# Combine weights of the expert stages: one stacked product in place of two, and no products of zeros

## The chip, the cores and the metric

The kernel runs on one core of one Trainium2 chip. The metric is the device time of one execution in microseconds. The kernel before took 1758.44 us in the median of three runs (1757.82 to 1759.22). Its profiled execution took 1742.47 us, of which the span from the first to the last instruction is 1740.7 us.

## The reference

The program applies eight sublayers in turn to `x` of 8 x 56 tokens of width 256, four of attention over a context and four feed-forward ones, each as `x = x + f(layernorm(x))`. The change touches the code of two of them, which are mixtures of experts. The first has 16 experts of 176 hidden units of which each token uses 4, and a shared expert of 704 units behind a sigmoid gate:

```python
router_logits = x @ gate_w.T
routing_probs = softmax(router_logits)
topk_w, topk_idx = top_k(routing_probs, K)
topk_w = topk_w / topk_w.sum(axis=-1, keepdims=True)
combine = (one_hot(topk_idx, E) * topk_w[..., None]).sum(1)
shared = _silu_mul(x @ shared_gate_up.T, SI) @ shared_down.T
shared = shared * sigmoid(x @ shared_gate_vec.T)
# for every expert e:
h = _silu_mul(x @ w_gu.T, I)
acc = acc + h @ w_d.T * cw[:, None]      # cw = combine[:, e]
return shared + sparse
```

The second has 8 experts of 512 units, of which each token uses 2, and a shared expert of 512 units without a gate. Everything is float32.

## The kernel before, in words

The stages follow each other with a barrier between them: window attention, lookup feed-forward, memory attention, `moe_1`, linear attention, quantised feed-forward, full attention, `moe_3`. `moe_1` and `moe_3` are two calls of one function, `moe`.

`moe` does not go expert by expert. The hidden units of all experts and of the shared one are laid end to end and cut into tiles of 128: 28 tiles in `moe_1`, 36 in `moe_3`. For each tile one transfer of 448 KB brings a pack of 128 rows x 896 columns: the gate and up weights (512 columns), the down weights (256), and 128 columns of ones and zeros that say to which expert each of the 128 hidden units belongs. Four packs are resident (`SLOTS`).

Every product of float32 operands is made of three products of rounded ones: ScalarE rounds an operand to fp32r (`hi`), VectorE subtracts (`lo`), and TensorE adds hi x hi, hi x lo and lo x hi in PSUM. `split_weights` does this for the packs and `hidden` and `gated` for the hidden units.

TensorE does three things for a tile:

- `up(n)`: 12 products of 448 columns, x times the gate and the up weights. It waits for the split weights and, from the third tile on, for ScalarE's silu and VectorE's product of two tiles before, which free its PSUM banks.
- `owner(n)`: spreads the combine weights over the tile. The stationary operand is the block of ones and zeros, the moving one the combine weights turned to [experts + 1, tokens]; the result in PSUM bank 6 has, for each hidden unit and token, the weight of its expert. The weights are split too, into `comb_hi` and `comb_lo`, each of 17 partitions in `moe_1` and 9 in `moe_3`, so this is two products of 448 columns that contract over 17 or 9 rows. It waits until VectorE has read the bank for the tile before (`scaled`). In `moe_1` every tile has an owner product; in `moe_3`, where an expert is exactly four tiles long, every fourth has.
- `down(n-1)`: 12 products of 256 columns, which add the hidden units of the tile before times the down weights to PSUM banks 0 and 1. It waits for `hid_lo`.

VectorE does for each tile: silu times up (`m_prod`), times the owner's bank (`m_hid`), the low part of the weights of tile n+2 (`m_w_lo`), the low part of the hidden units (`m_hid_lo`). ScalarE: silu (`m_gate_silu`), the high part of the weights (`m_w_hi`), the high part of the hidden units (`m_hid_hi`). The order on each engine is that in which the code is written; nothing is reordered by a planner.

At the start of a stage come the normalisation, the router's product, softmax and ranking on VectorE, `up` of tiles 0 and 1, and then two products of a row of zeros with a row of zeros (line 2321), 128 x 512 each, which write 0 to PSUM banks 0 and 1, since all products of `down` there are made with `start=False`. After `up(2)` four transposes turn the combine weights (line 2326), ScalarE copies them out as `comb_hi` (line 2381) and VectorE makes `comb_lo` (line 2458).

Line 2294 is a product of `up`, 2303 one of `owner`, 2311 one of `down`.

Of the kernel before, what the change touches and what calls it, by code (L numbers as in the profile page):

```python
# [18 lines left out]
F32 = mybir.dt.float32  # L19
# [9 lines left out]
P = 128  # L29
B, S, D = 8, 56, 256  # L30
SP = 64
PAIRS = B // 2
T = B * SP
TOK = B * S
# [142 lines left out]
def unpad(cols):  # L177

    return cols.rearrange("p (b s) -> p b s", b=B)[:, :, 0:S]


def packed(cols):

    return cols.rearrange("p (b s) -> p b s", b=B)
# [610 lines left out]
F32R = mybir.dt.float32r  # L795


def split(x, y):

    (x_hi, x_lo), (y_hi, y_lo) = x, y  # L800
    return (x_hi, y_hi), (x_hi, y_lo), (x_lo, y_hi)
# [1385 lines left out]

PACK = 4 * P + D + P
SLOTS = 4


def moe(core, tag, experts, top_k, tiles, shared_gate, per_owner):
# [11 lines left out]
    nc, dram, ps = core.nc, core.dram, core.psum  # L2204
    k_ln = core.new_norm()
    dve0 = core.dve_n
    ne = experts + 1
    nl = experts + int(shared_gate)
    ctx = ExitStack()
    with ctx:  # L2210
        def sb(name, shape, dt=F32):
            return ctx.enter_context(nc.sbuf_tensor(tag + name, shape, dt))
        w_gate = sb("gate", [P, DC, nl])
        w = sb("w", [P, SLOTS, PACK])
        before = sb("before", [P, experts, experts])
        zero = sb("zero", [1, 512])
        gate_silu = sb("gate_silu", [P, 2, TOK])
        prod = sb("prod", [P, 2, TOK])
        hid = sb("hid", [P, 2, T])
# [1 line left out]
        x_lo = sb("x_lo", [P, DC, T], F32R)  # L2221
        w_hi = sb("w_hi", [P, SLOTS, PACK], F32R)
        w_lo = sb("w_lo", [P, SLOTS, 4 * P + D], F32R)
        hid_hi = sb("hid_hi", [P, 2, T], F32R)
        hid_lo = sb("hid_lo", [P, 2, T], F32R)
        comb_hi = sb("comb_hi", [ne, T], F32R)
        comb_lo = sb("comb_lo", [ne, T], F32R)
        top = sb("top", [P, PAIRS])
        logit = sb("logit", [P, PAIRS, nl])
        prob = sb("prob", [P, PAIRS, experts])  # L2230
# [19 lines left out]
        def split(x, y):  # L2250

            (x_h, x_l), (y_h, y_l) = x, y
            return (x_h, y_h), (x_h, y_l), (x_l, y_h)
# [20 lines left out]
        def _(pe):  # L2274
# [3 lines left out]
            for t in range(PAIRS):  # L2278
                for c in range(DC):
                    ins = pe.matmul(ps[:, 7, t * nl:(t + 1) * nl], core.xn_cols[:, c, t * P:(t + 1) * P],  # L2280
                                    w_gate[:, c, :], start=(c == 0), stop=(c == DC - 1))
# [16 lines left out]
            def owner(n, s, first=False):  # L2298

                if not first:  # L2300
                    pe.wait_ge(scaled, n)
                for m, part in enumerate((comb_hi, comb_lo)):
                    ins = pe.matmul(packed(ps[:, 6, 0:TOK]), w_hi[0:ne, s, 4 * P + D:], unpad(part[:, :]),  # L2303
                                    start=(m == 0), stop=(m == 1))
                ins.then_inc(owner_mm, 1)

            def down(n, s):
                pe.wait_ge(hid_lo_ready, n + 1)
                for t in range(PAIRS):
                    for h, wt in split((hid_hi, hid_lo), (w_hi, w_lo)):  # L2310
                        ins = pe.matmul(ps[:, t // 2, (t % 2) * D:(t % 2 + 1) * D],  # L2311
                                        h[:, s % 2, t * P:(t + 1) * P], wt[:, s, 4 * P:4 * P + D],
                                        start=False, stop=False, skip_group_check=True)
                ins.then_inc(down_mm, 1)

            pe.wait_ge(x_lo_ready, DC)
            up(0, 0, first=True)
            up(1, 1, first=True)
            pe.wait_ge(cleared, 1)
            for a in range(2):  # L2320
                pe.matmul(ps[:, a, :], zero[0:1, 0:P], zero[0:1, :], start=True, stop=True,  # L2321
                          skip_group_check=True)
            up(2, 2)
            pe.wait_ge(combined, 1)
            for t in range(PAIRS):
                ins = pe.transpose(ps[0:ne, 7, t * P:(t + 1) * P], combine[:, t, :], core.ident[:, :])  # L2326
# [4 lines left out]
            for n in range(1, SLOTS):  # L2331
                if n % per_owner == 0:
                    owner(n, n)
                down(n - 1, n - 1)
            with pe.Fori(1, turns) as i:
                for s in range(SLOTS):
                    n = i * SLOTS + s
# [7 lines left out]
        def _(act):  # L2345
# [32 lines left out]
            silu(1, 1, first=True)  # L2378
            split_weights(3, 0, 3)
            act.wait_ge(comb_turned, 1)  # L2380
            act.copy(comb_hi[:, :], ps[0:ne, 7, :]).then_inc(comb_hi_ready, 1)
            for n in range(SLOTS):
                if n >= 2:
                    silu(n, n)
# [2 lines left out]
            with act.Fori(1, turns - 1) as i:  # L2387
                for s in range(SLOTS):
                    n = i * SLOTS + s
# [9 lines left out]
        @block.vector  # L2399
        def _(dve):  # L2400
            link = InOrder(dve, core.dve_step, dve0)
            dve.memset(zero[:, :], 0.0).then_inc(cleared, 1)
            core.ln_vector(dve, link, k_ln)
            link(dve.memset(hid[:, :, :], 0.0))

# [45 lines left out]
            else:  # L2451
# [3 lines left out]
                              ALU.mult).then_inc(combined, 1)  # L2455
            split_weights(3, 3)
            dve.wait_ge(comb_hi_ready, 1)
            dve.tensor_tensor(comb_lo[:, :], ps[0:ne, 7, :], comb_hi[:, :].bitcast(F32),
                              ALU.subtract).then_inc(comb_lo_ready, 1)

            def gated(n, i, s, more=True, early=False):
# [54 lines left out]
def layouts(a):  # L2516
# [66 lines left out]
    def pack(gate, up, down, owner, tiles, experts):  # L2583

        pad = tiles * P - len(gate)
        gate, up, down = (np.pad(w, ((0, pad), (0, 0))) for w in (gate, up, down))
        one = np.zeros((P, tiles * P), np.float32)
        one[owner, np.arange(len(owner))] = 1.0
        up_in = np.stack([gate, up]).reshape(2, tiles, P, DC, P).transpose(1, 4, 0, 3, 2)
        return np.concatenate([up_in.reshape(tiles, P, 4 * P), down.reshape(tiles, P, D),  # L2590
                               one.reshape(P, tiles, P).transpose(1, 0, 2)], 2)
# [60 lines left out]
```

## Time and profile before

| | |
|---|---|
| median of three runs | 1758.44 us |
| profiled execution | 1742.47 us |
| its span | 1740.7 us |
| TensorE matmul busy | 1534.3 us, 88% |
| VectorE busy | 1020.5 us, 59% |
| ScalarE busy | 707.9 us, 41% |
| mean granted TensorE clock | 0.944 of full |
| the stage `moe_1` | about 619 to 771 us |
| the stage `moe_3` | about 1565 to 1740.7 us |

The profile names an instruction by its line in the kernel and gives its start and its length. The shown length of a product includes its way through the array, so the products overlap on the page; what one costs TensorE is read from the distance between the starts of two in a row. A granted clock of 1.00 is 2.4 GHz, of 0.50 it is 1.2 GHz.

### The profile page before, as it was taken

How to read it: one execution, taken by the hardware profiler on the slowest of the kernel's cores; microseconds unless marked ns; L12 is line 12 of the kernel's file. 1: busy time of each engine (PE TensorE's matmuls, PEld its weight loads, DVE VectorE, ACT ScalarE, POOL GpSimd, SP SyncE). 2: the span in 40 equal slices, each digit the busy share in tenths (PEclk: the TensorE clock that was granted, in tenths of full speed). 3: DMA queues.
4: the chain of work that ended last, by engine and by line, in shares of the span. 5: the costliest groups of instructions: out<-in, count | busy, mean ns of one | idle time of the engine just before them, and what ended most of it. 6: DMA issues, size and time to landing. Idle time of an engine off the chain costs nothing. (4 is left out here: it accounts for less than half of the span.)

```text
span 1740.7 us, 29569 instructions
## 1 busy us (share of the span) xinstructions
PE 1534.3 (88%) x11206; PEld 1276.1 (73%) x11206; DVE 1020.5 (59%) x1500; ACT 707.9 (41%) x1261; POOL 196.1 (11%) x210
## 2 busy tenths in 40 slices
PE   5776779898979979977658999999999999998998
PEld 3454557686766768865547899999899999767997
DVE  5554456666887775544556555555556555336665
ACT  2343124454534444423133444544445444324443
POOL 3330003000069700000000000000000000000000
PEclk9998889999998989988878999999999999998999
DMA  5120153211020023310041010101100120023331
GB/s 166 50 58 0 49 178 135 94 40 75 35 107 2 1 89 106 95 35 1 0 143 60 9 63 36 37 36 72 38 37 36 62 69 2 7 67 118 116 106 53
DMA packets 27787, 108.12 MB, mean 62 GB/s; under 512 B 5670, under 2 KB 7846, under 8 KB 23142
## 3 DMA queue, kind: packets, MB, share of 16 engines
q1 hardware_dynamic: 24486, 98.24, 16.6%
q0 software_dynamic: 2624, 7.77, 1.5%
q8 instruction: 84, 1.38, 0.3%
q10 hardware_dynamic: 560, 0.46, 0.1%
q14 instruction: 33, 0.27, 0.0%
HBM read 106.00 MB, written 0.46 MB: 61 GB/s over the span
## 5 line engine op out<-in xcount | busy, mean ns | idle before, releaser
L1871 PE MATMUL psum<-a_r_hi,a_p_store 125*128 125x256 f32 x1344 | 259.9, 279 | 3.7 <-issue 3.0
L1871 PEld LDWEIGHTS psum<-a_r_hi,a_p_store 125*128 125x128 f32 x1344 | 215.9, 188 | 10.6 <-issue 3.6
L2019 ACT CAST a_p_store<-psum 125x512 fp32r<-125x512 f32 x168 | 98.5, 586 | 290.8 <-PE psum L1887 290.7
L2145 DVE TENSOR_TENSOR a_p_store<-psum,a_p_store 125x512 fp32r<-125x512 f32 x168 | 116.2, 691 | 163.5 <-ACT a_p_store L2019 163.5
L1871 PE MATMUL psum<-a_r_lo,a_p_store 125*128 125x256 f32 x672 | 186.4, 277 | 0.0
L1102 ACT ACTIVATE c_feat<-psum 125x512 f32<-125x512 f32 x192 | 99.2, 604 | 93.1 <-PE psum L1000 93.1
L1848 PE MATMUL psum<-a_t_hi,a_q_hi 128*128 128x500 f32 x336 | 131.7, 448 | 3.0 <-issue 3.0
L1213 DVE SCALAR_TENSOR_TENSOR c_w_all<-c_feat,c_mask_now,c_w_all 125x1024 f32<-125x1024 f32 x88 | 116.9, 1328 | 28.4 <-ACT c_feat L1102 26.2
L1871 PEld LDWEIGHTS psum<-a_r_lo,a_p_store 125*128 125x128 f32 x672 | 126.8, 189 | 6.2
L2123 DVE TENSOR_REDUCE a_neg_max<-psum 128x1 f32<-128x1500 f32 x56 | 96.4, 1721 | 30.1 <-DVE a_inv L2137 20.7
L1848 PE MATMUL psum<-a_t_lo,a_q_hi 128*128 128x500 f32 x336 | 104.7, 393 | 0.0
L1848 PE MATMUL psum<-a_t_hi,a_q_lo 128*128 128x500 f32 x336 | 104.1, 391 | 0.0
L1887 PE MATMUL psum<-ident,a_prob 128*125 128x128 f32 x672 | 101.9, 273 | 1.4 <-DVE a_p_store L2145 1.0
L2294 PE MATMUL psum<-m_x_hi,m_w_hi 128*128 128x448 f32 x256 | 96.8, 378 | 0.0
L2294 PE MATMUL psum<-m_x_lo,m_w_hi 128*128 128x448 f32 x256 | 96.3, 376 | 0.0
L2294 PE MATMUL psum<-m_x_hi,m_w_lo 128*128 128x448 f32 x256 | 96.0, 375 | 0.0
L2415 DVE TENSOR_TENSOR m_prod<-m_gate_silu,psum 128x448 f32<-128x448 f32 x64 | 39.6, 621 | 94.5 <-ACT m_gate_silu L2369 94.4
L1887 PEld LDWEIGHTS psum<-ident,a_prob 128*125 128x125 f32 x672 | 88.2, 187 | 3.0 <-issue 2.9
L1798 POOL COPY a_q_tile<-a_q_all 128x256 f32 x56 | 27.4, 491 | 554.1 <-DVE a_q_lo L2117 490.8
L2002 ACT ACTIVATE a_prob<-psum,a_neg_max 128x1500 f32<-128x1500 f32 x56 | 85.2, 1521 | 8.7 <-DVE a_neg_max L2123 8.7
L2311 PE MATMUL psum<-m_w_hi,m_hid_hi 128*128 128x256 f32 x256 | 77.0, 301 | 5.9 <-DVE m_hid_lo L2471 5.9
L2369 ACT ACTIVATE m_gate_silu<-psum 128x448 f32<-128x448 f32 x64 | 34.8, 543 | 112.0 <-PE psum L2294 112.0
(344 smaller groups left out, 3595.2 us busy)
## 6 DMA issues: line engine op xcount, KB each, us to landing
m_w<-in_m_pack SPq DMA_DIRECT2D x64, 448.0 KB, 3.3
c_ctx_t<-in_ctx_t SPq DMA_DIRECT2D x8, 1500.0 KB, 6.3
c_ctx_r<-in_ctx_r SPq DMA_DIRECT2D x8, 1500.0 KB
a_raw<-in_ctx_t SPq DMA_DIRECT2D x8, 1500.0 KB
a_raw<-in_ctx_r SPq DMA_DIRECT2D x8, 1500.0 KB
a_w<-in_a_w SPq DMA_DIRECT2D x32, 256.0 KB, 2.7
w_o<-in_w_o SPq DMA_DIRECT2D x1, 2048.0 KB, 15.1
f_w<-in_f_w SPq DMA_DIRECT2D x2, 1024.0 KB, 6.0
```

Source lines behind the costliest of these rows:

```text
L1102: act.activation(feat[:, u % 2, x, h, :], ps[0:KP, bank_of(u, 2 * x + h), :], ACT.Relu) \
L1213: dve.scalar_tensor_tensor(feat_sum[:, :, :], feat[:, u % 2, x, :, :], mask_now[:, t + x:t + x + 1], feat_sum[:, :, :], ALU.mult, ALU.add) ...
L1848: ins = pe.matmul(ps[:, 3 * (x % 2) + k, 0:KN], q[:, x % 2, c, :], t[:, b, c, k * KN:(k + 1) * KN], start=(m == 0), stop=(m == len(product ...
L1871: ins = pe.matmul(ps[:, 7, 0:D], p[:, t, :], v[:, t, :], start=(t == 0 and m == 0), stop=(t == KT - 1 and m == 2))
L1887: ins = pe.transpose(ps[0:KP, 6, y * P:(y + 1) * P], prob[:, x % 2, t * KP:(t + 1) * KP], core.ident[:, :])
L2002: act.activation(prob[:, x % 2, :].rearrange("p (k n) -> p k n", k=3), ps[:, 3 * (x % 2):3 * (x % 2) + 3, 0:KN], ACT.Exp, bias=neg_max[:, ...
L2019: act.copy(p_hi[:, 4 * u:4 * u + 4, :].rearrange("p t n -> p (t n)"), ps[0:KP, 6, :]).then_inc(p_hi_ready, 1)
L2123: dve.tensor_reduce(neg_max[:, x % 2:x % 2 + 1], ps[:, 3 * (x % 2):3 * (x % 2) + 3, 0:KN], AXIS.XY, ALU.max, negate=True).then_inc(maxed, 1)
L2145: dve.tensor_tensor(p_lo[:, p4, :].rearrange("p t n -> p (t n)"), ps[0:KP, 6, :], p_hi[:, p4, :].rearrange("p t n -> p (t n)").bitcast(F32 ...
L2294: ins = pe.matmul(packed(ps[:, 2 + 2 * k + s % 2, 0:TOK]), wt[:, s, at], tok(xt, c), start=(c == 0 and m == 0), stop=(c == DC - 1 and m == 2))
L2311: ins = pe.matmul(ps[:, t // 2, (t % 2) * D:(t % 2 + 1) * D], h[:, s % 2, t * P:(t + 1) * P], wt[:, s, 4 * P:4 * P + D], start=False, stop ...
L2415: dve.tensor_tensor(prod[:, s % 2, :], gate_silu[:, s % 2, :], ps[:, 4 + s % 2, 0:TOK], ALU.mult).then_inc(product, 1)
```

## The change

`comb_hi` and `comb_lo` become one tile `comb` of 128 partitions. It is set to zero at the start of the stage. ScalarE writes the high part to partitions 0 to `ne` - 1 (`ne` is 17 or 9), VectorE the low part to those from 32 on. The block of ones and zeros, which is made on the host, gets the same ones a second time 32 rows lower. One product over all 128 partitions then adds the two parts. The products of zeros and the row `zero` go; the first product of each PSUM bank in `down(0)` has `start=True`. ScalarE waits for the setting to zero before it writes `comb`.

```diff
+LO_ROW = 32
-        zero = sb("zero", [1, 512])
-        comb_hi = sb("comb_hi", [ne, T], F32R)
-        comb_lo = sb("comb_lo", [ne, T], F32R)
+        comb = sb("comb", [P, T], F32R)
...
-                for m, part in enumerate((comb_hi, comb_lo)):
-                    ins = pe.matmul(packed(ps[:, 6, 0:TOK]), w_hi[0:ne, s, 4 * P + D:], unpad(part[:, :]),
-                                    start=(m == 0), stop=(m == 1))
-                ins.then_inc(owner_mm, 1)
-
-            def down(n, s):
+                pe.matmul(packed(ps[:, 6, 0:TOK]), w_hi[:, s, 4 * P + D:], unpad(comb[:, :]),
+                          start=True, stop=True).then_inc(owner_mm, 1)
+
+            def down(n, s, first=False):
                 pe.wait_ge(hid_lo_ready, n + 1)
                 for t in range(PAIRS):
-                    for h, wt in split((hid_hi, hid_lo), (w_hi, w_lo)):
+                    for m, (h, wt) in enumerate(split((hid_hi, hid_lo), (w_hi, w_lo))):
                         ins = pe.matmul(ps[:, t // 2, (t % 2) * D:(t % 2 + 1) * D],
                                         h[:, s % 2, t * P:(t + 1) * P], wt[:, s, 4 * P:4 * P + D],
-                                        start=False, stop=False, skip_group_check=True)
+                                        start=(first and t % 2 == 0 and m == 0), stop=False,
+                                        skip_group_check=True)
...
-            pe.wait_ge(cleared, 1)
-            for a in range(2):
-                pe.matmul(ps[:, a, :], zero[0:1, 0:P], zero[0:1, :], start=True, stop=True,
-                          skip_group_check=True)
...
-                down(n - 1, n - 1)
+                down(n - 1, n - 1, first=(n == 1))
...
             act.wait_ge(comb_turned, 1)
-            act.copy(comb_hi[:, :], ps[0:ne, 7, :]).then_inc(comb_hi_ready, 1)
+            act.wait_ge(cleared, 1)
+            act.copy(comb[0:ne, :], ps[0:ne, 7, :]).then_inc(comb_hi_ready, 1)
...
-            dve.memset(zero[:, :], 0.0).then_inc(cleared, 1)
+            dve.memset(comb[:, :].bitcast(F32), 0.0).then_inc(cleared, 1)
...
-            dve.tensor_tensor(comb_lo[:, :], ps[0:ne, 7, :], comb_hi[:, :].bitcast(F32),
+            dve.tensor_tensor(comb[LO_ROW:LO_ROW + ne, :], ps[0:ne, 7, :], comb[0:ne, :].bitcast(F32),
                               ALU.subtract).then_inc(comb_lo_ready, 1)
...
+        one[LO_ROW + owner, np.arange(len(owner))] = 1.0
```

TensorE's row at the place of the products of zeros in `moe_1`, between `up(1)` and `up(2)`, before:

```order
L2294 MATMUL psum<-m_x_lo,m_w_hi 128x448
L2294 MATMUL psum<-m_x_hi,m_w_lo 128x448
L2321 MATMUL psum<-m_zero 128x512 [waits m1_cleared]
L2321 MATMUL psum<-m_zero 128x512
L2294 MATMUL psum<-m_x_hi,m_w_hi 128x448 [waits m1_product,m1_silued,m1_w_lo_ready]
```

The same place with the change (line 2293 is now the product of `up`):

```order
L2293 MATMUL psum<-m_x_lo,m_w_hi 128x448
L2293 MATMUL psum<-m_x_hi,m_w_lo 128x448
L2293 MATMUL psum<-m_x_hi,m_w_hi 128x448 [waits m1_product,m1_silued,m1_w_lo_ready]
L2293 MATMUL psum<-m_x_lo,m_w_hi 128x448
L2293 MATMUL psum<-m_x_hi,m_w_lo 128x448
```

`up(2)` follows `up(1)` directly, with the same three waits.

TensorE's row from the last product of `up(3)` over the first two owners to the first products of `down(0)`, before:

```order
L2294 MATMUL psum<-m_x_hi,m_w_lo 128x448
L2303 MATMUL psum<-m_comb_hi,m_w_hi 128x448 [waits m1_comb_lo_ready]
L2303 MATMUL psum<-m_comb_lo,m_w_hi 128x448
L2303 MATMUL psum<-m_comb_hi,m_w_hi 128x448 [waits m1_scaled]
L2303 MATMUL psum<-m_comb_lo,m_w_hi 128x448
L2311 MATMUL psum<-m_w_hi,m_hid_hi 128x256 [waits m1_hid_lo_ready]
L2311 MATMUL psum<-m_w_lo,m_hid_hi 128x256
```

And with the change (2301 is the owner's line, 2308 that of `down`):

```order
L2293 MATMUL psum<-m_x_hi,m_w_lo 128x448
L2301 MATMUL psum<-m_comb,m_w_hi 128x448 [waits m1_comb_lo_ready]
L2301 MATMUL psum<-m_comb,m_w_hi 128x448 [waits m1_scaled]
L2308 MATMUL psum<-m_w_hi,m_hid_hi 128x256 [waits m1_hid_lo_ready]
L2308 MATMUL psum<-m_w_lo,m_hid_hi 128x256
```

One product stands for each owner where two stood; the waits and everything around are where they were. VectorE and ScalarE have the same instructions in the same order as before, with other tiles as operands.

## Rows read from the trace of the kernel before

**Rows 1.** The page, busy time by engine over the span.

```profile
PE 1534.3 (88%) x11206; PEld 1276.1 (73%) x11206; DVE 1020.5 (59%) x1500; ACT 707.9 (41%) x1261; POOL 196.1 (11%) x210
```

**Rows 2.** Windows: us, busy time by engine (count), PE clock, DMA share, GB/s.

```profile
631.32:635.80 4.48, 4.48 (x13) 3.96 (x12) 4.38 (x5) 3.36 (x5) 0.00 (x0) 0.50 0.78 276
654.00:764.00 110.00, 110.00 (x611) 91.60 (x610) 62.76 (x93) 45.39 (x69) 0.00 (x0) 1.00 0.26 83
1604.00:1730.00 126.00, 126.00 (x755) 115.13 (x754) 82.68 (x122) 59.66 (x92) 0.00 (x0) 1.00 0.31 95
```

**Rows 3.** Timeline, PE in moe_3: start us, length us, engine, line, instruction.

```profile
1678.08 0.37 PE L2294 MATMUL psum<-m_x_hi,m_w_hi 128*128 128x448 f32 x1
...
1680.35 0.36 PE L2294 MATMUL psum<-m_x_hi,m_w_lo 128*128 128x448 f32 x1
1680.55 0.28 PE L2311 MATMUL psum<-m_w_hi,m_hid_hi 128*128 128x256 f32 x1
...
1681.98 0.37 PE L2294 MATMUL psum<-m_x_hi,m_w_hi 128*128 128x448 f32 x1
...
1686.67 0.37 PE L2294 MATMUL psum<-m_x_hi,m_w_hi 128*128 128x448 f32 x1
...
1690.58 0.37 PE L2294 MATMUL psum<-m_x_hi,m_w_hi 128*128 128x448 f32 x1
```

**Rows 4.** Timeline, PE in moe_1 around one owner, and the next owner.

```profile
656.38 0.36 PE L2294 MATMUL psum<-m_x_hi,m_w_lo 128*128 128x448 f32 x1
656.67 0.46 PE L2303 MATMUL psum<-m_comb_hi,m_w_hi 17*128 17x448 f32 x1
656.97 0.36 PE L2303 MATMUL psum<-m_comb_lo,m_w_hi 17*128 17x448 f32 x1
657.26 0.39 PE L2311 MATMUL psum<-m_w_hi,m_hid_hi 128*128 128x256 f32 x1
657.48 0.28 PE L2311 MATMUL psum<-m_w_lo,m_hid_hi 128*128 128x256 f32 x1
...
661.36 0.46 PE L2303 MATMUL psum<-m_comb_hi,m_w_hi 17*128 17x448 f32 x1
```

**Rows 5.** Line 2303: count, durations ns min/median/max, first and last start, forms.

```profile
L2303 PE MATMUL psum<-m_comb_hi,m_w_hi x37: 462/462/466, 645.2 to 1717.4; 17*128 17x448 f32 x28, 9*128 9x448 f32 x9
```

**Rows 6.** Timeline, the last tile of moe_1.

```profile
768.00 0.39 PE L2311 MATMUL psum<-m_w_hi,m_hid_hi 128*128 128x256 f32 x1 [1.10 <-DVE m_hid_lo L2471]
```

**Rows 7.** Timeline of moe_1, the products of zeros and VectorE beside them.

```profile
637.47 0.36 PE L2294 MATMUL psum<-m_x_hi,m_w_lo 128*128 128x448 f32 x1
637.76 1.98 PE L2321 MATMUL psum<-m_zero 1*128 1x512 f32 x4
...
638.14 1.15 DVE L2415 TENSOR_TENSOR m_prod<-m_gate_silu,psum 128x448 f32<-128x448 f32 x2
...
639.67 0.47 PE L2294 MATMUL psum<-m_x_hi,m_w_hi 128*128 128x448 f32 x1
```

**Rows 8.** Timeline of moe_3, the weights of tile 3 and the start of up(3).

```profile
1585.81 0.95 DVE L2409 TENSOR_TENSOR m_w_lo<-m_w,m_w_hi 128x768 fp32r<-128x768 f32 x1
...
1588.29 0.45 PE L2294 MATMUL psum<-m_x_hi,m_w_hi 128*128 128x448 f32 x1
```

**Rows 9.** Timeline of moe_1, from up(3) over owner(0) to down(2).

```profile
644.89 0.36 PE L2294 MATMUL psum<-m_x_hi,m_w_lo 128*128 128x448 f32 x1
...
645.48 0.36 PE L2303 MATMUL psum<-m_comb_lo,m_w_hi 17*128 17x448 f32 x1
645.95 0.62 DVE L2466 TENSOR_TENSOR m_hid<-m_prod,psum 128x448 f32<-128x448 f32 x1 [1.82 <-PE psum L2303]
...
651.82 0.69 DVE L2471 TENSOR_TENSOR m_hid_lo<-m_hid,m_hid_hi 128x512 fp32r<-128x512 f32 x1
...
652.57 0.39 PE L2311 MATMUL psum<-m_w_hi,m_hid_hi 128*128 128x256 f32 x1
```

**Rows 10.** Timeline, VectorE setting a tile to zero in moe_1.

```profile
624.56 0.91 DVE L2404 MEMSET m_hid<- 128x1024 f32 x1 [0.16 <-issue]
```

## The prediction

> **What bounds the kernel now.** I began with the page: TensorE is the busiest engine, 88% of the span [rows 1]. That share is a mean over eight stages, so I then asked for windows of the two stages that the change touches. Between 654 and 764 us in `moe_1` and between 1604 and 1730 us in `moe_3` TensorE is busy for every microsecond, at a granted clock of 1.00 (2.4 GHz), VectorE for 57 and 66% of it and ScalarE for 41 and 47% [rows 2]. So in the steady part of both stages the end comes earlier by exactly what TensorE no longer has to do, as long as nobody else becomes late.
>
> What an owner costs TensorE is to be read from the timeline, not from the lengths of its two products, since these overlap with their neighbours. In `moe_3` three tiles of four have no owner. The tile from 1686.67 to 1690.58 has none and takes 3.91 us; the one from 1681.98 to 1686.67 has one and takes 4.69 us [rows 3]. The difference, 0.78 us, is the price of one owner. `moe_1` has one in every tile and the same period, 656.67 to 661.36, 4.69 us [rows 4].
>
> **Where the 0.78 us sits.** A product of `up` (448 columns, 128 rows) follows the last after (1680.55 - 1678.08) / 12 = 0.206 us [rows 3]. Two owner products of the same 448 columns should cost 0.41 us; the remaining 0.37 us are stalls. They are seen in the starts: last `up` to first owner 0.29, first to second owner 0.30, second owner to `down` 0.29, first to second `down` 0.22 us [rows 4], where 0.206 three times and 0.119 (12 products of `down` in 1681.98 - 1680.55 = 1.43 us) would be the ordinary distances [rows 3]. The excess is 0.08 + 0.09 + 0.08 + 0.10 = 0.36 us. Is it the owner's wait on a semaphore, or that its operands have 17 or 9 rows where its neighbours have 128? The step from `up` to `down` in a tile without an owner also carries a wait (`hid_lo`), and passes at 0.20 us, 1680.35 to 1680.55 [rows 3]. So a wait that is already satisfied costs nothing, and I put the excess down to the change between few rows and 128 rows, once on the way in and once on the way out. The new product has 128 rows like its neighbours, so I take both stalls as gone.
>
> In the trace the steps into and out of the few-row products cost 0.36 us beyond the streaming [rows 3, 4]. The Trainium skill ("TensorEngine Tiling (Array Packing)", Key Properties) says that a change of the tiling mode, not just of the tile, drains TensorE. By that rule too the stalls go. The Trainium skill ("TensorE: Matmul & The Clock Gate", Step-by-step: what each phase is for) also says that the time of a weight load scales with the columns and that the row count does not matter; by this alone only one product's streaming would go, as in rival A below.
>
> **Steady owners.** New cost of an owner: one product, 0.206 us. Saved: 0.78 - 0.206 = 0.575 us. Line 2303 ran its first product 37 times, 28 of 17 rows and 9 of 9 rows [rows 5]: 28 owners in `moe_1`, 9 in `moe_3`. In `moe_1` the first four fall into the start of the stage, and the last one does not count: `down(27)` waits 1.10 us for `hid_lo` at the end [rows 6], a chain that starts at the end of `up(27)` and not at the owner. That leaves 23. In `moe_3` the first falls into the start, 8 remain. 31 x 0.575 = 17.8 us. Bounds: 31 x 0.206 = 6.4 us, if only one product's streaming goes, and 31 x 0.78 = 24.2 us, if the new one cost nothing at all. I take 17.8, since both bounding distances are shown at 128 rows.
>
> Who is late next? In `moe_3` three tiles in a row pass at 3.91 us each without idle time on TensorE [rows 2, 3], and VectorE, ScalarE and the transfer of 448 KB keep up. In `moe_1` the period will be 3.91 + 0.206 = 4.12 us, longer than that, with the same work on the other engines. So nothing new is late, cost 0.
>
> **The products of zeros.** From the last product of `up(1)` at 637.47 to `up(2)` at 639.67 it is 2.20 us [rows 7]; without them it could be 0.2, so up to 2.0 us per stage. But `up(2)` also waits for `m_prod` of tile 0. In `moe_1` VectorE starts the two `m_prod` only at 638.14; one takes about 0.62 (two overlap to 1.15) and ends at 638.76, and `up(2)` can start at 638.80. Saved: 639.67 - 638.80 = 0.87 us. Nobody else is in the way of that.
>
> In `moe_3` the ranking is small and `m_prod` early, so `up(2)` can come the full 2.0 us earlier, but the next cover is close: `up(3)` needs `m_w_lo` of tile 3, which ends at 1585.81 + 0.95 = 1586.76. TensorE would be there at 1588.29 - 2.0 = 1586.3. It starts at about 1586.81 and saves 1588.29 - 1586.81 = 1.48 us [rows 8]. Together 2.35 us, bounds 0 (if another condition holds `up(3)`) and 4.0 us.
>
> **The first owner.** Here TensorE is not the limit: `hid`, `hid_hi`, `hid_lo` of tile 0 have to be made before `down(0)`. From the last `up(3)` at 644.89 to `m_hid` at 645.95 it is 1.06 us [rows 9]. With one product it is 0.206 to the owner and then 645.95 - 645.48 = 0.47 us from the start of the last owner product to `m_hid`, 0.68 us in all. Saved: 0.38 us in each stage, 0.77 together. Owners 1 to 3 of `moe_1` I cost at nothing: `down(2)` starts at 652.57, right behind `hid_lo` at 651.82 + 0.69 = 652.51 [rows 9], so VectorE's chain sets it and passes on only the 0.38 us. If that cover were thinner than it looks, up to 3 x 0.575 = 1.7 us more would come.
>
> **The rest.** Setting `comb` to zero writes 512 values in each of 128 partitions where the row of zeros had 512 in one. 128 x 1024 took 0.91 us [rows 10], so this takes about 0.46; the old one took between nothing and that. It stands ahead of the normalisation, on the path: 0 to 0.5 us a stage, 0 to 1.0 in all. The length per partition is the same, so I take 0. ScalarE's new wait is for a tile that was set to zero ahead of the normalisation, long before: 0. The `start` bits and the second set of ones (same transfer of 448 KB) change no length: 0.
>
> **The sum.** 17.8 + 0.87 + 1.48 + 0.77 = 20.9, say 21 us. The profiled execution goes from 1742.47 to about 1721.5 us. The median of the runs is 16 us above the profiled execution (1758.44); what this is made of the trace doesn't show, and I assume it stays. Forecast: 1758.44 - 21 = 1737.4 us, 1.2% faster. A difference of 0.2% (3.5 us) is about what can be told from no change here.
>
> **Rivals.**
>
> A. The stalls stay, because they belong to the owner's place or its waits and not to its rows. Then an owner saves its second product alone: 31 x 0.206 = 6.4, plus 2.35 for the zeros, plus about 0.4 at the two first owners: 9.1 us, 1749.3 us. Against it: the step with a wait but without a change of rows, which passes at 0.20 us. For it: no product of 448 columns with a wait and 128 rows right after `up` is seen in a tile. Chance 0.10.
>
> B. The hidden units' chain takes the place of TensorE in `moe_1`. Say each `down` then waited 0.3 us for `hid_lo`: 31 x 0.3 = 9.3 us come back, 1746.7 us. Against it: `moe_3` runs the same chain at 3.91 us. Chance 0.03.
>
> C. Slower than before: TensorE's clock. With the products of zeros gone TensorE stands idle for about 1.1 us at the start of `moe_1`, and all stages behind it start at another moment. If this left the steady part at 1.2 GHz for a while, a tile would cost more: 12 products of `up` took 4.48 us at clock 0.50 [rows 2] and 2.47 at 1.00, a factor of 1.81, so 3.91 becomes 7.1 us, 3.2 more. At seven tiles of 64 the gain is gone; at eight, 25.6 - 21 = 4.6 us above before, 1763 us. Against it: both steady stretches show 1.00 from end to end, and the change leaves fewer gaps there. Chance 0.03.
>
> D. More than forecast: the first owners of `moe_1` count in full and a stretch at half clock between the stages goes, 5 to 8 us more, 1731 us. Chance 0.04.
>
> That the change does not do what it says I exclude: the order shows one product per owner and none of zeros.
>
> **How the numbers follow.** The forecast has 0.80, A 0.10, D 0.04, B 0.03, C 0.03. The forecast's own spread is 1733 to 1742: +-2 for the zeros and first owners, +-3 for stretches of half clock elsewhere that shift. For 8 in 10 I take 1730 to 1746, which also takes in D and leaves A, B and C out. Everything but C is more than 0.2% faster: faster 0.95; for a mixture of A and C within 0.2% 0.02; slower 0.03.
>
> **What would show it.** In the profile after: in `moe_1` an owner's start to the next 4.12 us; from the last `up` to the owner 0.21, from it to `down` 0.21, then 0.12 us. In `moe_3` the tile with an owner 4.12, without 3.91 us. No idle time of TensorE in the steady part. `moe_1` shorter by 23 x 0.575 + 0.87 + 0.38 = 14.5 us, `moe_3` by 8 x 0.575 + 1.48 + 0.38 = 6.5 us, all other stages as long as before. Wrong would be: 0.3 us steps around the owner (A), waits of `down` for `m_hid_lo` in the steady part (B), a clock under 1.00 there (C), or a change in stages that the diff doesn't touch.

## The result and the profile after

The changed kernel takes 1729.25 us in the median of four runs (1726.21 to 1729.78), the kernel before 1758.16 us in the same number (1757.82 to 1759.22). The ratio is 0.983, with a 95% interval from 0.981 to 0.985: 1.7% or 28.9 us faster. The forecast was 1737.4 us, 21 us faster, with a range from 1730 to 1746 us. The direction is right, the gain is larger than forecast, and the time is 0.75 us below the range. The profiled execution of the changed kernel took 1728.86 us with a span of 1727.1 us, against 1742.47 and 1740.7 us: there the gain is only 13.6 us. So the two ways of looking at it, 28.9 and 13.6 us, stand on either side of the 21 us, and this is what the experiments had to explain. Three of the 59 timed executions of the kernel before that stand beside the experiments, one of them of 4005.13 us, ran in a slower state and are left out of the medians and ratios below.

First the steady part of `moe_1` after the change, which answers to [rows 4]. The timeline of TensorE (start us, length us, engine, line, instruction):

```profile
693.41 0.36 PE L2293 MATMUL psum<-m_x_hi,m_w_lo 128*128 128x448 f32 x1
693.61 0.37 PE L2301 MATMUL psum<-m_comb,m_w_hi 128*128 128x448 f32 x1
693.82 0.28 PE L2308 MATMUL psum<-m_w_hi,m_hid_hi 128*128 128x256 f32 x1
693.94 0.28 PE L2308 MATMUL psum<-m_w_lo,m_hid_hi 128*128 128x256 f32 x1
...
697.66 0.36 PE L2301 MATMUL psum<-m_comb,m_w_hi 128*128 128x448 f32 x1
```

From the last `up` to the owner it is 0.20 us (0.29 before), from the owner to `down` 0.21 and to the second `down` 0.12 (0.22 before). Owner to owner is 4.05 us here and 4.11 in the next tile, in turn, on average 4.08, where it was 4.69. The same two stretches as in [rows 2], by windows (us, busy time by engine and count, PE clock, DMA share, GB/s):

```profile
658.00:755.00 97.00, 97.00 (x595) 92.10 (x594) 63.16 (x94) 45.68 (x70) 0.00 (x0) 1.00 0.30 94
1595.00:1715.00 120.00, 120.00 (x738) 113.60 (x737) 82.50 (x122) 59.60 (x90) 0.00 (x0) 1.00 0.32 99
```

TensorE is still busy without a gap and at full clock. Nobody else has become late. What the owner's line waited for is in its own view:

```profile
L2301 PE MATMUL psum<-m_comb,m_w_hi x37: 362/372/470, 649.9 to 1703.7; 128*128 128x448 f32 x37
its engine sat idle before it (us, times) until:
  DVE m_hid L2461: 1.9, 2
```

37 products remain of 74. The same view of line 2303 in the kernel before has one line more, `issue: 10.5, 34`: 34 times, 10.5 us in all, TensorE stood idle before these products though nothing that the profile shows held it. That line is gone.

At the start of the two stages, the places of [rows 7] and [rows 8]:

```profile
644.41 0.44 PE L2293 MATMUL psum<-m_x_hi,m_w_hi 128*128 128x448 f32 x1 [1.19 <-DVE m_prod L2410]
...
1579.63 0.47 PE L2293 MATMUL psum<-m_x_hi,m_w_hi 128*128 128x448 f32 x1 [0.26 <-DVE m_w_lo L2404]
```

These are `up(2)` of `moe_1`, now waiting for `m_prod`, and `up(3)` of `moe_3`, now waiting for `m_w_lo` of tile 3. Both are the waits that the prediction named as the next ones to hold TensorE.

### The stages one by one

Each stage begins with the same small instruction of GpSimd in its normalisation (line 155), so the distance between two of them is a stage's length. In the changed kernel, for `moe_1` and the stage behind it:

```profile
627.44 1.04 POOL L155 TENSOR_TENSOR rstd<-var_eps,minus_half 128x4 f32<-128x4 f32 x1 [22.74 <-DVE var_eps L146]
765.08 1.01 POOL L155 TENSOR_TENSOR rstd<-var_eps,minus_half 128x4 f32<-128x4 f32 x1 [136.59 <-DVE var_eps L146]
```

`moe_1` is 765.08 - 627.44 = 137.6 us long. `moe_3` starts at 1561.73 by the same row. In the first trace of the kernel before, `moe_1` and `moe_3` start at

```profile
621.94 1.04 POOL L155 TENSOR_TENSOR rstd<-var_eps,minus_half 128x4 f32<-128x4 f32 x1 [22.71 <-DVE var_eps L146]
...
1567.86 1.01 POOL L155 TENSOR_TENSOR rstd<-var_eps,minus_half 128x4 f32<-128x4 f32 x1 [107.22 <-DVE var_eps L146]
```

The same way for every kernel that was run (us; the last stage to the end of the span; memory attention is 390.1 to 391.7 and lookup 41.1 to 41.7 us everywhere and left out):

| execution | window attention | moe_1 | linear | quantised | full attention | moe_3 | span |
|---|---|---|---|---|---|---|---|
| before, the trace read for the prediction | 180.8 | 152.9 | 39.2 | 64.1 | 689.7 | 172.8 | 1740.7 |
| before, x1_same | 184.4 | 157.2 | 39.4 | 68.9 | 689.3 | 173.0 | 1753.7 |
| before, x10_same2 | 192.9 | 157.2 | 39.4 | 69.0 | 689.8 | 173.1 | 1762.7 |
| before, x11_same3 | 184.3 | 157.2 | 39.4 | 69.8 | 689.6 | 172.8 | 1753.6 |
| after | 186.3 | 137.6 | 38.7 | 68.9 | 689.1 | 165.4 | 1727.1 |
| after, x5_after | 187.0 | 137.6 | 38.7 | 69.2 | 686.7 | 167.5 | 1727.8 |
| after, x12_after2 | 180.7 | 137.6 | 38.6 | 70.0 | 689.7 | 165.7 | 1723.4 |
| x2_owner | 191.5 | 138.1 | 37.9 | 68.0 | 688.8 | 167.1 | 1733.6 |
| x3_zeros | 184.6 | 152.1 | 38.1 | 68.5 | 689.5 | 170.5 | 1744.5 |
| x4_two128 | 180.9 | 144.3 | 37.8 | 69.3 | 690.9 | 170.2 | 1735.8 |
| x6_one64 | 184.5 | 147.2 | 39.3 | 68.4 | 689.9 | 169.5 | 1740.0 |
| x7_one96 | 184.2 | 138.4 | 38.2 | 68.1 | 688.0 | 166.3 | 1724.7 |
| x8_fill | 189.3 | 137.6 | 38.8 | 69.2 | 687.3 | 165.7 | 1729.1 |
| x9_before_fill | 189.5 | 152.9 | 39.1 | 64.0 | 690.0 | 172.7 | 1749.5 |

Window attention, which the change does not touch, varies by 12 us from execution to execution. That is more than half the forecast gain, and one pair of traces says little unless the stages are compared singly. The table also takes the 13.6 us between the first two traces apart: `moe_1` and `moe_3` gained 15.3 + 7.4 = 22.7 us, but window attention was 5.5 us and the quantised stage 4.8 us longer in the trace after, and the other stages together 1.1 us shorter.

### The profile page after: what moved, and what is told of

Same layout as the page of the kernel before. It is cut to its first block and busy times, and to the rows that moved or that the text cites. A ratio compares the mean times of both kernels' runs of the same rounds, so it can differ in the third digit from the quotient of the medians.

```text
span 1727.1 us, 29481 instructions
## 1 busy us (share of the span) xinstructions
PE 1516.3 (88%) x11161; PEld 1278.8 (74%) x11161; DVE 1019.9 (59%) x1500; ACT 707.9 (41%) x1261; POOL 196.8 (11%) x210
## 5 line engine op out<-in xcount | busy, mean ns | idle before, releaser
L2308 PE MATMUL psum<-m_w_hi,m_hid_hi 128*128 128x256 f32 x256 | 73.4, 287 | 8.6 <-DVE m_hid_lo L2466 8.6
L1848 PEld LDWEIGHTS psum<-a_t_hi,a_q_lo 128*128 128x128 f32 x336 | 63.7, 190 | 13.3
```

What stands on the lines that cost most here:

```text
L1848: ins = pe.matmul(ps[:, 3 * (x % 2) + k, 0:KN], q[:, x % 2, c, :], t[:, b, c, k * KN:(k + 1) * KN], start=(m == 0), stop=(m == len(product ...
```

## The experiments

Theory R: the stall belongs to the change between few rows and 128 rows. Rival A: it belongs to the owner's place or its waits. For the part of the result above the forecast, theory P: it comes from stages that the change doesn't touch; theory S: the kernel before usually loses more in its expert stages than the trace read for the prediction shows.

### x1_same, x10_same2, x11_same3: the kernel before again

No edit.

> The kernel before, unchanged, as a control. Theory P (only the two expert stages changed; the 6 us by which the measured gain of 28.9 us exceeds the 22.7 us that the two traces show inside the expert stages belong to other stages, whose half-clock stretches fall differently from execution to execution): the profiled execution and the timed runs need not agree; somewhere between 1742 and 1760 us, ratio 1.000, and the stage-by-stage differences between this trace and the first trace of the kernel before lie outside moe_1 and moe_3 (each within 0.5 us of 152.8 and 171.3 us). Theory S (the kernel before loses more in its expert stages in timed runs than its first trace shows): a trace whose total is near 1758 us has the extra time in moe_1 or moe_3, period of a tile with an owner above 4.69 us.

> Another look at the kernel before, for the length of its stages. Theory S: moe_1 either 152.9 or 157.2 us, nothing between. Theory P: moe_1 152.9 us, and the spread of the total in window attention and the quantised stage.

> A further look at the kernel before: moe_1 152.9 or 157.2 us by theory S, 152.9 us by theory P.

Timed, the control took 1755.88 us in the median of 12 runs, the kernel before beside it 1753.69 us in the median of 27, from 1738.61 to 1764.68; the ratio is 1.000 (0.997 to 1.003). In the table `moe_1` takes 157.2 us in all three traces, and 152.9 us only in the first: theory S, as far as `moe_1` goes. `moe_3` is the same in all four, and the rest by which the totals differ lies in window attention and the quantised stage, as theory P had it. A tile's period stays at 4.69 us; the 4.3 us sit in one place. Windows of x1_same, of which the first holds the first owners:

```profile
648.00:656.00 8.00, 6.50 (x31) 4.61 (x30) 4.24 (x8) 3.03 (x5) 0.00 (x0) 0.84 0.03 13
656.00:664.00 8.00, 8.00 (x30) 6.96 (x30) 3.65 (x6) 2.22 (x4) 0.00 (x0) 0.52 0.37 118
664.00:672.00 8.00, 8.00 (x47) 6.55 (x46) 4.32 (x7) 3.70 (x6) 0.00 (x0) 1.00 0.17 57
```

The last column but two is the clock: 0.84, then 0.52, and 1.00 again. In the 8 us at 0.52 (about 1.2 GHz) TensorE made 30 products, at 1.00 it made 47. What it did before the clock fell is in its timeline:

```profile
650.63 0.46 PE L2303 MATMUL psum<-m_comb_hi,m_w_hi 17*128 17x448 f32 x1 [0.78 <-DVE m_hid L2466]
...
652.00 0.38 PE L2311 MATMUL psum<-m_w_hi,m_hid_hi 128*128 128x256 f32 x1 [0.71 <-DVE m_hid_lo L2471]
...
653.17 0.28 PE L2311 MATMUL psum<-m_w_hi,m_hid_hi 128*128 128x256 f32 x1
653.29 0.28 PE L2311 MATMUL psum<-m_w_lo,m_hid_hi 128*128 128x256 f32 x1
...
656.21 0.41 PE L2311 MATMUL psum<-m_w_hi,m_hid_hi 128*128 128x256 f32 x1
656.42 0.41 PE L2311 MATMUL psum<-m_w_lo,m_hid_hi 128*128 128x256 f32 x1
```

It waited 0.78 us for the first `m_hid` and 0.71 us for the first `m_hid_lo`, then ran `down` products 0.12 us apart until 653.4, and from then on 0.21 us apart. The first trace has the same two waits and no drop behind them:

```profile
646.62 0.46 PE L2303 MATMUL psum<-m_comb_hi,m_w_hi 17*128 17x448 f32 x1 [0.78 <-DVE m_hid L2466]
...
648.00 0.39 PE L2311 MATMUL psum<-m_w_hi,m_hid_hi 128*128 128x256 f32 x1 [0.72 <-DVE m_hid_lo L2471]
```

```profile
646.00:654.00 8.00, 6.60 (x42) 5.29 (x43) 6.56 (x11) 4.78 (x8) 0.00 (x0) 1.00 0.10 15
```

[Rows 2] have 1.00 for what follows. x10_same2 and x11_same3 show x1_same's picture again:

```profile
664.00:672.00 8.00, 8.00 (x31) 6.98 (x31) 3.97 (x6) 2.53 (x4) 0.00 (x0) 0.51 0.36 118
```

```profile
655.00:663.00 8.00, 8.00 (x31) 6.95 (x30) 3.53 (x6) 2.10 (x4) 0.00 (x0) 0.53 0.38 118
```

The first fence is x10_same2, the second x11_same3. The expectation of theory S had put the extra time into the tile's period, and that part of it is wrong: it is the clock behind the first owners.

Two more places differ by the clock. In `moe_3` TensorE waits 2.16 us for the first `m_hid_lo`, and in three of the four traces of the kernel before, the first one included, the clock is at half for some 3.5 us behind that wait (0.57 in 1595.00 to 1599.00 of the first trace; [rows 2] begin behind it). It costs this kernel nothing that can be seen: the stage is 172.8 to 173.0 us with it and 173.1 without, in x10_same2, where TensorE waits 0.21 and 0.96 us more for the next `m_hid_lo` instead. And the quantised stage takes 64.1 us in the first trace, where its clock is back at 1.00 from 862.02 to 870.02, and 68.9 us in x1_same, where it is 0.50 from 862.55 to 878.55.

### x2_owner: the stacked owner alone

```diff
 (the changed kernel)
+        zero = sb("zero", [1, 512])
...
+            pe.wait_ge(cleared, 2)
+            for a in range(2):
+                pe.matmul(ps[:, a, :], zero[0:1, 0:P], zero[0:1, :], start=True, stop=True, ...)
             up(2, 2)
...
-                down(n - 1, n - 1, first=(n == 1))
+                down(n - 1, n - 1)
...
+            dve.memset(zero[:, :], 0.0).then_inc(cleared, 1)
```

> The stacked owner product alone, the products of zeros kept. Theory R (the stall belongs to the change between few rows and 128 rows): period of a tile with an owner 4.12 us, gain in the stages 17.8 + 0.8 = about 18.6 us. Rival A (the stall belongs to the owner's place or wait): the changed kernel's trace already speaks against it; it would give 7 us. Theory P adds to either some microseconds of either sign from other stages.

Ratio 0.986 (0.981 to 0.991), 1732.15 us in the median of six runs, 21.5 below the kernel before beside it. `moe_1` and `moe_3` are 138.1 and 167.1 us. Against the first trace of before that is 14.7 + 5.7 = 20.4 us, against the usual one 19.0 + 5.9 = 24.9 us. The expected 18.6 us hold for the first comparison within 2 us; the other 4.3 us are the drop in `moe_1`, which this trace doesn't have.

### x3_zeros: the products of zeros alone

```diff
-            pe.wait_ge(cleared, 1)
-            for a in range(2):
-                pe.matmul(ps[:, a, :], zero[0:1, 0:P], zero[0:1, :], start=True, stop=True, ...)
...
-                                        start=False, stop=False, ...
+                                        start=(first and t % 2 == 0 and m == 0), stop=False, ...
```

> The products of zeros alone removed, the two short owner products kept. By the sum of the prediction moe_1 gains 0.87 us and moe_3 1.48 us, 2.35 us together; period of an owner tile stays 4.69 us. If the total moves by clearly more than 2.4 us in either direction while the two stages move by 2.4 us, that is theory P at work: other stages change when only their starting moment changes.

Ratio 0.996 (0.993 to 0.999), 1747.03 us in the median of 12 runs, 6.7 us less than the kernel before beside it; the interval allows 2 to 12 us. A removal that should be worth 2.35 us seems to give nearly three times that. The stages say why: `moe_1` 152.1 us, 0.8 us below the first trace (forecast 0.87) and 5.1 below the usual one; `moe_3` 170.5, 2.4 below (forecast 1.48). The owner's period is 4.69 us as before. The clock behind the first owners, in about the same microseconds of the stage as above, is 1.00:

```profile
657.00:665.00 8.00, 8.00 (x44) 6.49 (x42) 4.01 (x6) 2.88 (x5) 0.00 (x0) 1.00 0.43 132
```

So the removal did not only take out its own products, it also moved the waits of the start, and this trace has no drop behind them; one trace doesn't show that it never has one. Theory P is not needed: 157.2 + 173.0 - 152.1 - 170.5 = 7.6 us in the two stages cover what was timed.

### x4_two128: two owner products, of 128 rows each

```diff
-        comb_hi = sb("comb_hi", [ne, T], F32R)
-        comb_lo = sb("comb_lo", [ne, T], F32R)
+        comb_hi = sb("comb_hi", [P, T], F32R)
+        comb_lo = sb("comb_lo", [P, T], F32R)
...
-                    ins = pe.matmul(..., w_hi[0:ne, s, 4 * P + D:], unpad(part[:, :]), ...)
+                    ins = pe.matmul(..., w_hi[:, s, 4 * P + D:], unpad(part[:, :]), ...)
...
+            dve.memset(comb_hi[:, :].bitcast(F32), 0.0).then_inc(cleared, 1)
+            dve.memset(comb_lo[:, :].bitcast(F32), 0.0).then_inc(cleared, 1)
```

> Two owner products as before, but each over all 128 rows (the rest of the rows are zeros), products of zeros kept. Theory R: both stalls go, the second product stays: owner costs 2 x 0.206 = 0.41 us, period 4.32 us, gain 31 x 0.37 = 11.5 us in the stages. Rival A: the stalls stay, period 4.69 us, gain 0.

This is the experiment for the larger term of the sum: no product is removed, both only grow from 17 or 9 to 128 rows, and two tiles are set to zero at the start of the stage. TensorE's timeline:

```profile
700.90 0.36 PE L2294 MATMUL psum<-m_x_hi,m_w_lo 128*128 128x448 f32 x1
701.11 0.37 PE L2303 MATMUL psum<-m_comb_hi,m_w_hi 128*128 128x448 f32 x1
701.32 0.36 PE L2303 MATMUL psum<-m_comb_lo,m_w_hi 128*128 128x448 f32 x1
701.52 0.28 PE L2311 MATMUL psum<-m_w_hi,m_hid_hi 128*128 128x256 f32 x1
701.63 0.28 PE L2311 MATMUL psum<-m_w_lo,m_hid_hi 128*128 128x256 f32 x1
...
705.43 0.37 PE L2303 MATMUL psum<-m_comb_hi,m_w_hi 128*128 128x448 f32 x1
```

The steps are 0.21, 0.21, 0.20 and 0.11 us in place of 0.29, 0.30, 0.29 and 0.22, with the waits and the order unchanged, and the period is 4.32 us as theory R said. Rival A is out, and with it the reading by which the number of rows would not matter. Ratio 0.993 (0.990 to 0.996), 1742.49 us, 11.2 us below the kernel before beside it. In the stages it is 8.6 + 2.6 = 11.2 us below the first trace of before, for 11.5 expected. In `moe_1` this trace has a drop of its own: behind the same waits of 0.78 and 0.71 us the clock is 0.57 from 649.00 to 653.00 and 1.00 in the next 4 us, about a third as long as in x1_same.

### x5_after, x12_after2: the changed kernel again

No edit.

> The changed kernel again, beside fresh runs of the kernel before. The first comparison gave -28.9 us, the traces of the stages -22.7 us, the owner alone -22 us against the pooled runs of the kernel before. Theory P (stages that the diff does not touch vary by several us from execution to execution, and the first four runs of before were by chance on the high side): the gain falls to 21 to 26 us. Theory S (before loses several us more in its expert stages in a part of its executions): the gain stays at 25 to 30 us. In the trace: moe_1 137.6 +- 0.5 us, moe_3 165.4 +- 0.5 us.

> A third look at the changed kernel: moe_1 137.6 us again in both theories; moe_3 165.4 or 167.4 us, with or without one stretch of half clock behind its start.

1728.6 us in the median of six runs, the kernel before 1757.41 in the median of twelve, 28.8 us apart; the ratio is 0.985 (0.982 to 0.988), which allows 21 to 32 us. The medians lie where theory S had them, but this interval alone doesn't rule out theory P. `moe_1` is 137.6 us in all three traces of the changed kernel, without the drop. `moe_3` is 165.4, 167.5 and 165.7 us: outside the 165.4 +- 0.5 us expected in x5_after, whose clock is 0.57 from 1584.00 to 1588.00, behind the wait of 2.16 us, where the other two have 1.00.

### x6_one64 and x7_one96: the one product over 64 or 96 rows

```diff
-                pe.matmul(packed(ps[:, 6, 0:TOK]), w_hi[:, s, 4 * P + D:], unpad(comb[:, :]),
+                pe.matmul(packed(ps[:, 6, 0:TOK]), w_hi[0:64, s, 4 * P + D:], unpad(comb[0:64, :]),
```

In x7_one96 the 64 is 96 in both places.

> The changed kernel with its one owner product contracting over rows 0 to 63 in place of 0 to 127 (both parts of the weights lie in there, the result is the same). Theory R, that any number of rows that makes the array work in smaller row tiles stalls on the way in and out: the steps around the owner are 0.29 and 0.29 us again, the owner costs 0.206 + 0.37 = 0.57 us, period 4.48 us, and the kernel is 31 x 0.37 = 11.5 us slower than the changed one (about 10 us faster than before). Rival: only 32 or fewer rows stall: no difference from the changed kernel.

> The same with rows 0 to 95. If row tiles come in 32, 64 and 128 rows, 96 rows run as a tile of 128: no stall, period 4.12 us, as the changed kernel. If every number of rows below 128 stalls: period 4.48 us and 11.5 us slower than the changed kernel.

The 64 rows hold both parts of the weights, so the result is the same. The timeline of x6_one64:

```profile
690.65 0.36 PE L2293 MATMUL psum<-m_x_hi,m_w_lo 128*128 128x448 f32 x1
690.94 0.46 PE L2301 MATMUL psum<-m_comb,m_w_hi 64*128 64x448 f32 x1
691.33 0.39 PE L2308 MATMUL psum<-m_w_hi,m_hid_hi 128*128 128x256 f32 x1
691.55 0.28 PE L2308 MATMUL psum<-m_w_lo,m_hid_hi 128*128 128x256 f32 x1
...
695.43 0.46 PE L2301 MATMUL psum<-m_comb,m_w_hi 64*128 64x448 f32 x1
```

and the view of the owner's line:

```profile
L2301 PE MATMUL psum<-m_comb,m_w_hi x37: 462/462/465, 648.3 to 1715.9; 64*128 64x448 f32 x37
its engine sat idle before it (us, times) until:
  issue: 10.5, 34
```

The step in is 0.29 us, the step out 0.39 (0.29 expected), the first `down` to the second 0.22: 0.37 us in all beyond 0.206, 0.206 and 0.12, the same sum as around the two owner products in [rows 4], with another split. The period is 4.49 us, where theory R said 4.48. With 34 stalls of "issue" it looks like the kernel before with one product less. The median is 1744.1 us, 15.5 us above the changed kernel (expected 11.5); in the stages it is 9.6 us in `moe_1` and 2.0 to 4.1 us in `moe_3`. The ratio to before is 0.994 (0.991 to 0.997). With 96 rows:

```profile
691.90 0.36 PE L2293 MATMUL psum<-m_x_hi,m_w_lo 128*128 128x448 f32 x1
692.11 0.36 PE L2301 MATMUL psum<-m_comb,m_w_hi 96*128 96x448 f32 x1
692.31 0.28 PE L2308 MATMUL psum<-m_w_hi,m_hid_hi 128*128 128x256 f32 x1
```

No stall, period 4.11 us, 1727.55 us. So 17 and 64 rows stall between neighbours of 128 rows, and 96 do not. This agrees with the Trainium skill ("TensorEngine Tiling (Array Packing)", Available Configurations), which lists row tiles of 32, 64 and 128 rows: by that list 96 rows need the one of 128, and the mode would not change.

### x8_fill and x9_before_fill: TensorE kept busy in its first waits

```diff
             owner(0, 0, first=True)
+            keep_busy(3 if per_owner == 1 else 9)    # products into PSUM bank 7 that nobody reads
             for n in range(1, SLOTS):
                 if n % per_owner == 0:
                     owner(n, n)
+                if n == 1 and per_owner == 1:
+                    keep_busy(4)                      # 3 in x9_before_fill
```

> The changed kernel, and in the waits of TensorE for the first hidden units products whose result nobody reads (3 and 4 of 448 columns in moe_1, 9 in moe_3, into PSUM bank 7, which is free by then). Theory C (in a part of the executions the wait of 0.8 to 2.2 us there drops the clock to 1.2 GHz for some 3 to 10 us; seen in the control's moe_1, 157.2 against 152.9 us): the clock stays at 1.00 behind the start of both stages, moe_1 and moe_3 no longer vary, and the median falls by 1 to 4 us below the changed kernel. Without such drops in the changed kernel: no difference, or up to 0.4 us slower where a filling product delays down(0).

> The kernel before with products whose result nobody reads in TensorE's first waits (3 and 3 of 448 columns in moe_1, 9 in moe_3, into PSUM bank 7). Theory S+C (the kernel before loses 3 to 5 us more than its first trace shows in a part of its executions, because those waits drop the clock): the clock stays at 1.00 behind the start, moe_1 152.5 to 153.2, moe_3 171.5 to 173.2 us, and the median falls by 2 to 4 us. Theory P (the rest of the gain lies in stages that the change does not touch): no difference, ratio 1.000 within 0.002.

In the kernel before, six more products in `moe_1` and nine in `moe_3` make it faster: ratio 0.997 (0.994 to 0.999), 1748.66 against 1756.97 us, for 2 to 4 us expected. Its `moe_1` is 152.9 us, and the stretch behind the first owners has its clock:

```profile
653.00:661.00 8.00, 8.00 (x44) 5.79 (x43) 4.76 (x9) 3.55 (x6) 0.00 (x0) 1.00 0.04 16
661.00:669.00 8.00, 7.94 (x46) 6.69 (x47) 5.68 (x9) 3.57 (x6) 0.00 (x0) 1.00 0.38 118
```

TensorE is busy for all of the first eight microseconds, where it was for 6.5 in x1_same. One trace without the drop would show little, as one in four of the unfilled kernel has none either. The timed runs say more: the mean granted clock is 0.940 to 0.947 in all twelve of them, while eleven of the 17 of the kernel before beside them have 0.935 or less. This bears out that the drop hangs on these waits. Of the 8.3 us between the medians (the interval allows 2 to 10) 4.3 are in `moe_1` and 0.3 in `moe_3` by the traces. The rest was not expected: the quantised stage, which the edit doesn't touch, takes 64.0 us here and 68.9 to 69.8 us in the three traces with the drop. The first trace of the kernel before, also without the drop, has 64.1. Whether the one brings the other isn't shown; x3_zeros and the changed kernel have no drop and still 68.5 to 70.0 us. The changed kernel gains nothing by such products, 1730.41 against 1728.6 us: its traces do not have the drop in `moe_1`, so there is nothing to win there, and the 1 to 4 us of theory C did not come.

## Why the prediction was wrong, point by point

**The price of an owner.** Forecast 0.78 us before and 0.206 after, period 4.12; measured 4.08 on average. 23 x (4.69 - 4.08) = 14.0 us where the term had 23 x 0.575 = 13.2. Right, 0.8 us too small. x4_two128 and x6_one64 confirm the two halves of it separately: 0.37 us for the stalls, 0.2 us for the second product.

**The last owner and owners 1 to 3.** Counted at nothing. From `down(0)` to `down(2)` of `moe_1` it is 4.57 us before (652.57 - 648.00) and 4.57 us after (656.96 - 652.39), where `down(2)` now waits 0.75 us for `hid_lo`: owners 2 and 3 give nothing, and owner 1 stands in the wait ahead of `down(0)`. In the profile after, `down(27)` waits longer than in [rows 6], since everything on TensorE ahead of it became shorter and VectorE's chain did not:

```profile
758.26 0.39 PE L2308 MATMUL psum<-m_w_hi,m_hid_hi 128*128 128x256 f32 x1 [1.69 <-DVE m_hid_lo L2466]
```

1.69 us in place of 1.10, and the difference, 0.59 us, is the last owner's saving. Right.

**The products of zeros.** `up(2)` of `moe_1` comes 16.97 us after the stage's start (644.41 - 627.44) where it was 17.73 (639.67 - 621.94): 0.76 us for the 0.87 forecast. In `moe_3` `up(3)` waits for `m_w_lo` as forecast, and 1579.63 - 1561.73 = 17.90 us stand against 1588.29 - 1567.86 = 20.43. Of these 2.5 us some 1.5 are the forecast ones: in the other two traces of the changed kernel the 17.90 are 19.07 and 18.83. The other microsecond is the moment at which the clock rises in `up(0)` and `up(1)`, which varies between executions of the same kernel.

**The first owner.** 0.38 us per stage forecast. Between x3_zeros and the changed kernel only the owners differ: `down(0)` of `moe_1` comes 25.27 us after the stage's start there (651.13 - 625.86) and 24.95 us here (652.39 - 627.44), that of `moe_3` 23.36 and 22.96 us. 0.32 and 0.40 us: right.

**The sum over the stages.** Against the trace that the prediction read, `moe_1` gained 152.9 - 137.6 = 15.3 us (forecast 14.5) and `moe_3` 172.8 - 165.4 = 7.4 (forecast 6.5; 5.4 with x5_after, which has the stretch at half clock). The sum for the stages was 1.8 us too small, and no step up to here fails by more than a microsecond.

**The step that failed** is the one from the profiled execution to the runs: "The median of the runs is 16 us above the profiled execution (1758.44); what this is made of the trace doesn't show, and I assume it stays". It does not all stay. 4.3 us of it are the drop of the clock in `moe_1`, which three of four profiled executions of the kernel before have and none of three of the changed one. [Rows 2] showed a clock of 1.00 in an execution that was the exception. With it the two stages gain 157.2 + 173.0 - 137.6 - 166.2 (the mean of three) = 26.4 us. Timed, the difference was 28.9, and 28.8 in the second comparison (1757.41 - 1728.6), with intervals of about 3 and 5 us on either side; the medians of before in the three later sets of runs were 1753.7, 1757.4 and 1757.0 us. The rest, 2 to 3 us, is within these intervals; I can't assign it. Quantised feed-forward (64.1 us in the trace read, 68.9 to 69.8 in the other three of before) and window attention (180.8 us, and 184.3 to 192.9) make up the rest of the 16 us. The changed kernel has the first too (68.9 to 70.0 us), and its window attention varies in the same way (180.7 to 187.0 us), so this part of the assumption held in the main.

**The range.** It allowed 3 us for stretches of half clock "elsewhere that shift". The change shifted one inside its own stage, behind the waits whose length it altered, and that alone was more. Rival C named the mechanism, waits at the start that leave the clock low behind them, but only with the other sign; rival D had the right sign and nearly the time (1731 us), with a chance of 0.04, but put it on the first owners, which gave nothing, and on a stretch between the stages. Rivals A and B are out by x4_two128 and by the busy windows after.

**What stays open**: why these waits drop the clock in the kernel before for some 10 us, in three executions of four, in x4_two128 for a third of that, and not in the traces of x2_owner, x3_zeros or the changed kernel. The changed kernel waits there longer (0.91 us for `m_hid_lo` in place of 0.72) and has another wait of 1.19 us before `up(2)`. It is then not the sum of the idle time alone that decides. Filling the waits shows that they are a condition, not that they are the only one. I did not find a rule in these traces.

## What to carry to other kernels

Here a product over 64 rows, or two in a row over 17 or 9, between products over 128 rows cost 0.37 us beyond the streaming at full clock, nearly as much as two products of 448 columns; at 96 or 128 rows nothing is added. So pad such a product (x4_two128) or stack two into one (the change). Ask for the price of such an item by comparing two periods of the loop, one with it and one without: this gave 0.78 us where the sum of streaming would have given 0.41. And when the profiled execution is clearly faster than the runs, look at more executions before the range is set: the first trace was the one in four without a drop of the clock in `moe_1`.

## What the runs showed of the hardware that I had not expected

- Waits of 0.78 and 0.71 us within 3 us were followed by about 10 us at half clock, which cost 4.3 us in `moe_1`, in three of four profiled executions of the kernel before; with six products in the waits the trace has no drop, and the timed runs are 8.3 us faster and at a higher mean clock.
- The quantised stage takes 64 us or 68 to 70 us, by how long its clock stays at half: 64.1 and 64.0 us in two traces, the longer time in the other twelve.
- In the changed kernel every second tile runs its `up` products 0.200 us apart and the next one 0.206 us apart. 695.25 to 697.66 is 2.41 us for twelve, 691.75 to 693.61 is 1.86 for nine. With 96 rows in the owner the periods were 4.11 us. The cause was not looked for.
- Setting 128 x 512 to zero, in the changed kernel, and 1 x 512, in x1_same, take the same 0.48 us; the partitions cost nothing, as taken in the prediction.
